# Causal attention in a fused graph and expert kernel: softmax sums of every key tile by products on TensorE, a ring of four tiles of exponentials, the inverse in halves, a later output product and unscaled router rows

## The diff under test

- Every key tile is summed by products with ones on TensorE, in its own slot, right behind its value products. GpSimd's addition of pairs is gone.
- The ring of exponential tiles has four buffers in place of seven.
- The inverse of the sums is taken by VectorE in two halves of 128 columns, in slots 1 and 2 of the next block; the product with it is GpSimd's.
- The output product comes in slot 5 in place of slot 2 (in the last slot, where a block has fewer), VectorE's addition one slot later and behind the row maxima of its slot, the statistics of the block in slot 7 in place of slot 4.
- The router's rows are turned unscaled, and the inverse root is multiplied onto the logits; VectorE's pass over the rows is gone.
- The masks of the diagonal tiles are products of 128 columns for each head in place of up to 256.

```diff
@@ -20,7 +20,7 @@
 TP = NT * P
 NH, NKV, HD = 4, 2, 32
-EBUF = 7
+EBUF = 4
 NE = 8
...
@@ -181,8 +179,7 @@
         h_bytes = H1[:, :, :].rearrange("p t c -> p (t c)")
-        E = ([tmp[:, 1024 * k:1024 * k + 1024] for k in range(4)]
-             + [h_bytes[:, 1280 + 1024 * k:2304 + 1024 * k] for k in range(2)] + [E_last[:, :]])
+        E = [tmp[:, 1024 * k:1024 * k + 1024] for k in range(EBUF)]
         sl = [tmp[:, 768 * k:768 * k + 768] for k in range(2)]
...
@@ -306,36 +304,28 @@
             return ps[:, (0, 1, 7)[a % 3], :]
+        def out_slot(i):
+
+            return min(5, slots(i) - 1)
+
+        def outs_from(b):
+
+            return tile_number(b + 1, out_slot(b + 1)) + 2
+
         def pair_number(i, k):
-            return tile_number(i, k) + max(0, i - 1) + (1 if i > 0 and k > 3 else 0)
+            n = tile_number(i, k)
+            return n + sum(outs_from(b) <= n for b in range(LAST))
         def out_number(b):
-            return pair_number(b + 1, 3) + 1 if b + 1 < NB else tile_number(NB, 0) + LAST
-
-        def summed_at(i, p):
-
-            return min(2 * p + 4, slots(i) - 1)
-
-        def sums_up_to(i):
-
-            return i * (i + 3) // 2
-
-        def sum_number(i, k):
-
-            return sums_up_to(i) + (k // 2 if k < 2 * i else i + k - 2 * i)
-
-        def sum_of_tile(n):
-
-            i = next(i for i in range(NB) if n < tile_number(i + 1, 0))
-            return sum_number(i, n - tile_number(i, 0))
+            return outs_from(b) + b if b < LAST else tile_number(NB, 0) + LAST
         def score_banks(r):
             return ps[:, 2 + r % 2 * 2:4 + r % 2 * 2, :]
         def stats_slot(i):
-            return min(4, slots(i) - 1)
+            return min(7, slots(i) - 1)
...
@@ -549,16 +539,10 @@
-            def pair_sum(i, p):
-
-                n = tile_number(i, 2 * p)
-                pool.wait_ge(e_ready, n + 2)
-                pool.wait_ge(pv_done, n + 1)
-                both, more = E[n % EBUF], E[(n + 1) % EBUF]
-                if p == 0:
-                    both = both.rearrange("p (a q) -> p a q", q=BT)[:, :, P:BT]
-                    more = more[:, 0:2 * BT].rearrange("p (a q) -> p a q", q=P)
-                pool.tensor_tensor(both, both, more, ALU.add).then_inc(e_paired, 1)
+            def normal_values(b):
+
+                pool.wait_ge(ot_inverse, 2 * (b + 1))
+                pool.tensor_tensor(OT[:, 0:BT], OT[:, 0:BT], OT[:, BT:2 * BT], ALU.mult).then_inc(ot_normal, 1)
...
@@ -636,12 +620,13 @@
             for i in range(NB):
                 for k in range(slots(i)):
-                    if k % 2 == 1 and k < 2 * i:
-                        pair_sum(i, k // 2)
+                    if i > 0 and k == 3:
+                        normal_values(i - 1)
                     n = tile_number(i, k)
                     if weight_of(n):
                         low_half(n)
                     routing_along(n)
+            normal_values(LAST)
             place_rows(LATER)
...
@@ -779,7 +764,7 @@
                 act.wait_ge(s_ready, n + 1)
                 if n >= EBUF:
-                    act.wait_ge(e_summed, sum_of_tile(n - EBUF) + 1)
+                    act.wait_ge(e_summed, n + 1 - EBUF)
                 pair = score_banks(pair_number(i, k))
...
@@ -1105,11 +1090,11 @@
                 dve.sem_inc(negm_done, 1)
-            def normal_values(b):
+            def inverse_sums(b, t):
                 dve.wait_ge(ot_ready, b + 1)
-                link(dve.reciprocal(OT[:, BT:2 * BT], OT[:, BT:2 * BT]))
-                dve.tensor_tensor(OT[:, 0:BT], OT[:, 0:BT], OT[:, BT:2 * BT], ALU.mult).then_inc(ot_normal, 1)
+                part = OT[:, BT + t * P:BT + (t + 1) * P]
+                dve.reciprocal(part, part).then_inc(ot_inverse, 1)
...
@@ -1151,11 +1136,6 @@
                 dve.wait_ge(roots_ready, g + 1)
-            def rms_normalized(b):
-                wait(dve, turned, P4N + b)
-                dve.tensor_tensor(nb_[:, :, :], U[:, 2 * b:2 * b + 2, :],
-                                  rows(RSTD[:, 2 * b:2 * b + 2], C), ALU.mult).then_inc(norm_ready, 1)
-
             def weighted_turn(b):
...
@@ -1169,8 +1149,9 @@
                 nonlocal a_seen
                 dve.wait_ge(a_ready, a_seen + 1)
-                link(dve.tensor_copy(LG[:, 2 * b:2 * b + 2, :],
-                                     row_bank(a_seen)[:, 0:2 * NE].rearrange("p (t e) -> p t e", t=2)))
+                link(dve.tensor_tensor(LG[:, 2 * b:2 * b + 2, :],
+                                       row_bank(a_seen)[:, 0:2 * NE].rearrange("p (t e) -> p t e", t=2),
+                                       rows(RSTD[:, 2 * b:2 * b + 2], NE), ALU.mult))
                 dve.sem_inc(lg_kept, 1)
...
@@ -1305,26 +1283,26 @@
                 for k in range(slots(i)):
                     n = tile_number(i, k)
-                    if i > 0 and k == 3:
-                        add_output(i - 1)
                     for b, f, last in row_fills(n):
                         row_max(b, *fill_of(b, f))
                         if last:
                             block_max()
                     for b in last_filled(n - 1):
                         negated_max(b)
-                    if i > 0 and k == 1:
-                        normal_values(i - 1)
+                    if i > 0 and k in (1, 2):
+                        inverse_sums(i - 1, k - 1)
+                    if i > 0 and k == min(out_slot(i) + 1, slots(i) - 1):
+                        add_output(i - 1)
                     if i > 0 and k == stats_slot(i):
                         out_moments(i - 1)
                     routing_along(n)
-            normal_values(LAST)
+            for t in range(2):
+                inverse_sums(LAST, t)
             add_output(LAST)
             out_moments(LAST)
             mean_squares(LATER)
+            weighted_turn(LAST)
             inverse_roots(LATER)
-            rms_normalized(LAST)
-            weighted_turn(LAST)
             keep_logits(LAST)
...
@@ -1487,14 +1465,15 @@
                 diagonal = j == b
                 keys = P if diagonal and t == 0 else BT
-                if diagonal:
-                    pe.matmul(bank[:, 0:2 * keys], ident16,
-                              maskA[:, t, :].rearrange("p (h k) -> p h k", h=2)[:, :, 0:keys],
-                              start=True, stop=False, skip_group_check=True)
                 for h in range(2):
                     ins = pe.matmul(bank[:, h * keys:(h + 1) * keys], Qs[:, b, 2 * g + h, t * P:(t + 1) * P],
-                                    Ks[:, g, j * BT:j * BT + keys], start=not diagonal, stop=True,
+                                    Ks[:, g, j * BT:j * BT + keys], start=h == 0 or not diagonal, stop=not diagonal,
                                     skip_group_check=True)
+                if diagonal:
+                    late = slice(keys - P, keys)
+                    ins = pe.matmul(bank[:, 0:2 * keys].rearrange("p (h k) -> p h k", h=2)[:, :, late], ident16,
+                                    maskA[:, t, :].rearrange("p (h k) -> p h k", h=2)[:, :, late],
+                                    start=False, stop=True, skip_group_check=True)
                 ins.then_inc(a_ready, 1)
...
@@ -1527,8 +1506,8 @@
                                     Qs[:, i, 2 * g:2 * g + 2, q0:BT], start=True, stop=k >= 2)
                     if k < 2:
-                        ins = pe.matmul(out_, ident16,
-                                        maskB[:, u, :].rearrange("p (h q) -> p h q", h=2)[:, :, q0:BT],
+                        ins = pe.matmul(out_.rearrange("p (h q) -> p h q", h=2)[:, :, 0:P], ident16,
+                                        maskB[:, u, :].rearrange("p (h q) -> p h q", h=2)[:, :, q0:q0 + P],
                                         start=False, stop=True)
...
@@ -1550,8 +1529,6 @@
                 n = tile_number(i, k)
-                if k < 2 * i:
-                    pe.wait_ge(e_paired, i * (i - 1) // 2 + k // 2 + 1)
                 q0 = P if k == 1 else 0
...
@@ -1579,10 +1556,10 @@
                 nonlocal a_filled
-                pe.wait_ge(norm_ready, P4N + b + 1)
+                pe.wait_ge(out_step, b + 1)
                 wait(pe, rows_read, a_filled - 2)
                 for t in range(2):
-                    ins = pe.transpose(row_bank(a_filled)[:, t * P:(t + 1) * P], nb_[:, t, :], ident)
+                    ins = pe.transpose(row_bank(a_filled)[:, t * P:(t + 1) * P], U[:, 2 * b + t, :], ident)
                 ins.then_inc(a_ready, 1)
...
@@ -1661,12 +1638,8 @@
                     routing_along(n)
                     values(i, k)
-                    for p in range(i):
-                        if summed_at(i, p) == k:
-                            sums(i, 2 * p)
-                    if k >= 2 * i:
-                        sums(i, k)
-                    if i > 0 and k == 2:
+                    sums(i, k)
+                    if i > 0 and k == out_slot(i):
```

(12 more changed lines are left out.)

## What the kernel has to compute

```python
# stage 1 (not touched): graph attention over a 3327 x 3327 adjacency -> x
h = rmsnorm(x, ln1_w)
q = (h @ wq.T).reshape(1, N, 4, 32)          # 4 heads of 32
k = (h @ wk.T).reshape(1, N, 2, 32)          # 2 key heads, each used by 2 heads
v = (h @ wv.T).reshape(1, N, 2, 32)
q, k = rope(q), rope(k)
scores = einsum('bhtd,bhsd->bhts', q, k) / sqrt(32)
scores = where(causal, scores, -1e30)
att = softmax(scores, axis=-1)
x = x + einsum('bhts,bhsd->bhtd', att, v).reshape(1, N, 128) @ wo.T
flat = rmsnorm(x, ln2_w)
probs = softmax(flat @ router_w.T)           # 8 experts
tp, ti = top_k(probs, 2)
# stage 3 (not touched): each token through its 2 experts, weighted, added to x
```

## Baseline

| | before |
|---|---|
| median of 3 executions | 1004.18 us (1004.18 to 1009.08) |
| the profiled execution, its own time | 1007.19 us |
| its span, first to last instruction | 1004.6 us |
| TensorE matmul busy (PE) | 821.2 us, 82% |
| weight load busy (PEld) | 541.5 us, 54% |
| VectorE busy (DVE) | 771.5 us, 77% |
| ScalarE busy (ACT) | 542.2 us, 54% |
| GpSimd busy (POOL) | 425.6 us, 42% |
| mean granted clock of TensorE | 0.913 of full speed |
| chain that ended last, by engine | PE 38%, DVE 37%, issue 14%, POOL 6% |

### Its profile

One profiled execution on the slowest core, in us unless ns is written; L12 is line 12 of the kernel. 1 busy time (PEld: TensorE's weight loads), 2 busy tenths in 40 slices (PEclk: granted clock), 3 DMA queues, 4 the chain that ended last, 5 costly groups with the idle time before them and its releaser, 6 DMA issues.

```text
span 1004.6 us, 21316 instructions
## 1 busy us (share of the span) xinstructions
PE 821.2 (82%) x7672; PEld 541.5 (54%) x7672; DVE 771.5 (77%) x1525; ACT 542.2 (54%) x841; POOL 425.6 (42%) x366
## 2 busy tenths in 40 slices
PE   3679999999988788888787788878977783699990
PEld 2458888888876534444343344433432221488880
DVE  6879999999995478788868787888786344377773
ACT  2458888888876424464543244534544653366650
POOL 3410000000004701276388578557547774167762
PEclk9789999999999879899899799998997986799995
DMA  9203544636432359999100000000000000222215
GB/s 324 100 1 138 223 187 167 244 137 236 175 136 43 87 185 157 152 151 146 51 1 2 17 23 27 1 4 26 7 1 6 18 12 1 54 77 68 76 57 204
DMA packets 57632, 93.44 MB, mean 93 GB/s; under 512 B 4748, under 2 KB 49000, under 8 KB 53690
## 3 DMA queue, kind: packets, MB, share of 16 engines
q1 hardware_dynamic: 53754, 85.20, 31.7%
q0 software_dynamic: 3776, 6.88, 2.0%
HBM read 63.60 MB, written 24.27 MB: 87 GB/s over the span
## 4 chain that ended last, share of the span: by engine, by line
PE 38%; DVE 37%; issue 14%; POOL 6%; ACT 2%; DMA 2%; SPq 0%; DVEq 0%; POOLq 0%; ACTq 0%
DVE cm L1084 8%; PE ps L1545 6%; PE ps L1705 6%; PE ps L1527 6%; DVE U L979 6%; PE ps L1495 5%; DVE tmp L972 5%; PE ps L1558 3%; PE ps L1717 3%; DVE OT L1111 2%; DVE OT L1112 2%; POOL slot_outs L655 1%; PE ps L1416 1%; POOL tmp L538 1%; POOL half_bytes L542 1%
## 5 line engine op out<-in xcount | busy, mean ns | idle before, releaser
L1084 DVE TENSOR_REDUCE cm<-ps 128x2 f32<-128x512 f32 (+1 forms) x364 | 223.0, 665 | 69.5 <-PE ps L1495 68.5
L787 ACT ACTIVATE tmp<-ps 128x1024 f32<-128x1024 f32 (+1 forms) x104 | 101.4, 978 | 123.1 <-PE ps L1527 93.6
L1416 PE MATMUL ps<-half_bytes 128*128 128x256 f16 x1014 | 140.5, 276 | 1.4 <-DVE half_bytes L944 1.4
L1429 PE MATMUL ps<-Qs,U 128*128 128x257 f16 x676 | 131.8, 275 | 4.5 <-DVE U L979 2.8
L1495 PE MATMUL ps<-Ks,Qs 128*128 128x256 f16 (+1 forms) x728 | 119.6, 288 | 11.5 <-DVE cm L1084 11.5
L538 POOL TENSOR_TENSOR tmp<-tmp 128x512 f32<-128x512 f32 x13 | 16.5, 1266 | 253.5 <-DVE tmp L1065 253.5
L1431 PE MATMUL ps<-Qs,U 128*128 128x129 f16 x676 | 122.5, 221 | 0.0
L1527 PE MATMUL ps<-Qs,Ks 128*128 128x512 f16 (+1 forms) x364 | 120.3, 405 | 1.2 <-DVEq L1106 1.2
L708 ACT ACTIVATE tmp<-ps 128x512 f32<-128x512 f32 x169 | 100.9, 597 | 33.9 <-PE ps L1416 33.2
L972 DVE SCALAR_TENSOR_TENSOR tmp<-adj_bytes,tmp 128x512 f32<-128x512 int32 x169 | 115.4, 683 | 3.8 <-ACT tmp L708 3.1
L979 DVE TENSOR_TENSOR U<-tmp,U 128x512 f16<-128x512 f32 x169 | 115.3, 682 | 0.1
(11 more groups left out here) (179 smaller groups left out, 1402.8 us busy)
## 6 DMA issues: line engine op xcount, KB each, us to landing
adj_bytes<-in_adj SPq DMA_DIRECT2D x26, 1664.0 KB, 10.2
slot_rows<-blank SPq DMA_DIRECT2D x6, 2405.0 KB, 41.8
half_bytes<-in_w SPq DMA_DIRECT2D x3, 1536.0 KB, 9.9
Qs<-slot_rows SPq DMA_DIRECT2D x33, 130.0 KB, 2.2
adj_bytes<-in_rope SPq DMA_DIRECT2D x1, 3328.0 KB, 11.7
Qs<-half_bytes SPq DMA_DIRECT2D x24, 64.0 KB, 2.0
slot_outs<-Qs POOLq DMA_INDIRECT x66, 2.7
X<-in_x SPq DMA_DIRECT2D x2, 512.0 KB, 7.6
```

The costliest lines, as they stand in the source:

```text
L787: act.activation(dst, pair, ACT.Exp, scale=SCALE).then_inc(e_ready, 1)
L1084: dve.tensor_reduce(cm[:, t, 2 * g:2 * g + 2, j:j + 1].rearrange("p h j -> p (h j)"), row_bank(a_seen)[:, 0:2 * keys].rearrange("p (h k) - ...
L1416: ins = pe.matmul(ps[:, m % GRING, w * BT:(w + 1) * BT], qa[:, 0, jt * P:(jt + 1) * P], ka[:, 1, i * BT:(i + 1) * BT], start=(k == 0), sto ...
L1429: pe.matmul(bank[:, 0:HW16], Gh[m % GRING][:, at:at + P], H16[:, 2 * j + w, :], start=(j == 0 and w == 0), stop=False, skip_group_check=True)
```

## A guess before measuring

The prediction took TensorE to set the pace in the attention stage. Its terms, 37 - 28 - 9 - 5 - 8 - 3 + 2 = -14 us, gave 990 us, with 976 to 1006 as the range.

## On the chip

Faster: a run takes 4.6% less time than it did.

The changed kernel takes 959.35 us (median of 4, 956.82 to 960.7) against 1004.18 us; the ratio is 0.954, 95% interval 0.951 to 0.958. The forecast was 990 us with 976 to 1006 as the range: the direction was right, the gain of 45 us is three times the 14 us forecast.

What follows compares the result with a forecast made beforehand.

Steps and rivals of the forecast that it cites:

- The step that failed: Attention, GpSimd's pair sums: TensorE seldom waited for them, so their end itself was to give nothing.
- A term of -8 us: VectorE relieved of 22 us of products, and granted clock nearer to 1 with fewer holes in TensorE's work: -8 us, an estimate.
- Its opening: Attention stage: TensorE sets the pace, since between 700 and 716 us the chain of waits runs almost wholly over its matmuls.
- +37 us for 78 more sums: Attention on TensorE: 182 key-tile sums in place of 104, 0.43 us each, 33.5 us more, about +37 us at the granted clock.
- -28 us for the later output product: Three slots later, TensorE's 31.5 us wait for VectorE's inverse and product vanishes except in the short first blocks: -28 us.
- +2 us: Attention: a new wait of the scores for the output's addition, which now follows the row maxima of its slot: +2 us.
- -9 us for the router rows: Turn of the router rows: its 9.0 us wait for the normalized rows goes: -9 us.
- -5 us for the masks: Diagonal mask products of 512 columns (0.21 us each) halve: 52 x 0.1 us = -5 us.
- The -3 us behind the last block: After the last attention block, the shorter inverse and the missing normalization give -3 us.
- The way to the other side: Attention: output product waits become waits for VectorE's row maxima, only half of 37 us returns, about 1016 us; slower 0.11.

## Review

### Why the prediction had the direction right and the size wrong

**The cause of the gain.** It is the end of GpSimd's additions of pairs, and the reason is VectorE, not the sums. With only the sums changed in the kernel before (every key tile summed on TensorE, no addition on GpSimd) it took 955.5 us of 1004 to 1006, the whole gain of the change. With the same sums and GpSimd still adding as many buffers of the same shape that nobody reads, it took 1006.4 us. So the additions themselves cost 51 us of this kernel, by their mere running. That run had a ring of four in place of seven, but the changed kernel has the ring of four too. In the run with only the sums changed VectorE was busy 723.3 us, in the one with the unread additions 775.0 us, with the same operations. The chain of work that ended last, from 372 us to the last output product, lies 95 us on VectorE and 290 us on TensorE without the additions, and 155 and 287 us with them (summed over its pieces). With the additions put back into the changed kernel it took 984.6 us against 959.35, 25 us more with 78 sums less.

How they cost it is seen in the trace of before (timeline, 638 to 656 us, VectorE's normalization of router rows beside GpSimd's addition):

```profile
638.34 2.35 POOL L561 TENSOR_TENSOR H<-H,E_last 128x1024 f32<-128x1024 f32 x1 [4.31 <-ACT E_last L787]
...
638.62 2.35 DVE L1156 TENSOR_TENSOR nb<-U,stat 128x256 f32<-128x256 f32 x1
...
641.02 0.44 PE L1585 MATMUL ps<-tab,nb 128*128 128x128 f32 x2 [1.10 <-DVE nb L1156]
...
651.95 0.42 DVE L1156 TENSOR_TENSOR nb<-U,stat 128x256 f32<-128x256 f32 x1 [0.24 <-DVE LG L1172]
```

One and the same operation takes 2.35 us when a GpSimd addition is under way (it ends 0.28 us after that addition does) and 0.42 us at 651.95 us, where none is (a shorter operation of GpSimd begins 0.12 us after it), and TensorE waits for it, 1.10 us in the row shown. The product for the output did the same, because TensorE's values of slot 2 release the addition of the block's second pair about when VectorE comes to that product. Nine of the thirteen products took over 1 us; all nine overlap such an addition and end 0.28 to 0.29 us after it; the other four took 0.42 to 0.43 us (timeline of before, 724 to 736 us):

```profile
731.44 2.34 POOL L561 TENSOR_TENSOR tmp<-tmp 128x1024 f32<-128x1024 f32 x1 [1.86 <-PE ps L1545]
731.93 2.12 DVE L1112 TENSOR_TENSOR OT<-OT 128x256 f32<-128x256 f32 x1
...
734.11 0.71 PE L1569 MATMUL ps<-small,OT 128*128 128x128 f32 x4 [2.85 <-DVE OT L1112]
```

The Trainium skill, "SBUF — State Buffer", section "SBUF: two separate sides", says that VectorE and GpSimd arbitrate for a shared pair of ports to the SBUF (the main on-chip memory), which an operation of VectorE with two SBUF inputs needs too, as an exclusive lock for a whole instruction. This case's traces agree: with the additions 2169 and 1103 ns, without them 570 and 562 ns, and one-input reductions unchanged at 684 and 686 ns. In one point they differ: an operation of VectorE that began during one addition did not come next, but was held until the end of up to three further additions that began after it (the last part has the rows). There the measurement decides.

**The step that failed.** It is the term that was put at nothing. The prediction said that TensorE seldom waited for the pair additions (right: 1.9 us in all in the waits of TensorE, 0.8 + 0.6 + 0.5), "so their end itself gives nothing". It looked only for who waits for GpSimd's result. The cost was in the length of VectorE's operations, and it was booked under VectorE: the 1.72 us of the product were taken as the price of the work, although the trace has a 128x256 addition of VectorE with one input in the PSUM (TensorE's output memory) at 407 ns, and the product's own shortest time is 424 ns with a median of 2124. A term of -8 us stood for VectorE's relief and the clock together; the additions were worth 51 us. Its opening, that TensorE sets the pace in the attention, was read from 16 us of the chain: from 372 to 839 us the chain of before lies 233 us on TensorE, but also 179 us on VectorE and 20 us on GpSimd.

**+37 us for 78 more sums: wrong in this place.** Their 0.43 us each are real TensorE time, but with the additions running they hardly lengthened the kernel. In the kernel before with every tile summed on TensorE and the additions kept running unread, the time rose by no more than 1.5 us (1006.44 against 1004.91 of the kernel before in the same runs; interval 0.0% to 0.3%): TensorE was busy 15 us more, while its wait for the output product fell from 31.5 to 24.9 us and its time at half clock, from 372 us to the last output product, from 77.9 to 51.2 us. How the 33 us were absorbed was not separated further, and no run shows what the 78 sums cost where there are no additions.

**-28 us for the later output product: the wait was read rightly, the remedy was not the one that counted.** The wait fell from 31.5 to 3.9 us. But with the product put back into its early slot, whole and on VectorE, the changed kernel took 953.9 us, 5 us less than with the late one. Without the additions the early product is waited for only 9.6 us, and the late one has prices of its own: 4.0 us of waits of the scores for the output's addition, which the prediction had (+2 us), and the weights below.

**-9 us for the router rows, -5 us for the masks.** The wait for the normalized rows went as said (9.0 us to nothing), but the end of the additions alone cut it to 5.9 us, so that much of the 9 us belonged to the additions, whose end was put at nothing. The masks were not tried alone. The -3 us behind the last block did not come: from the last copy of values and sums to the end it is 169.4 us before and 169.1 us after.

**The clock.** Expected was a granted clock nearer to 1, and it rose from 0.913 to 0.950 over the span. In the kernel before, TensorE waited at nine output products for one of the long products of VectorE, and at eight of the nine a half-clock stretch begins within 1.2 us of the end of the wait (waits of 3.59 and 2.85 us end at 685.1 and 734.1 us, half clock begins at 683.9 and 735.1 us). Filling those waits with useless products, nothing else changed, made the kernel 8.5 us faster (997.1 us), with 30 us less at half clock. Without the additions the same 8296 matmuls took 816.2 us of TensorE's time in place of 836.3, with 6.8 us at half clock in the attention in place of 51.2, and TensorE's waits for VectorE between 370 and 860 us fell from 61.9 to 32.0 us. By this account some 20 of the 51 us came as shorter matmuls and the larger part as shorter waits; this is an estimate from the traces, as no run held the clock fixed. The clock follows from the same cause.

**What the change could not cash in.** With the other parts of the change the attention reaches key tile 46 earlier: ScalarE wants the third set of expert weights at 471.6 us, and the load lands at 482.6 us, behind six writes of blank rows in the same queue: 11.0 us of wait, 9.0 us of it passed to TensorE. With the load ahead of the last such write the changed kernel took 948.9 us. So all parts beside the sums are worth up to 6.6 us (955.5 to 948.9, and the kernel with the sums alone still held a wait of 2.4 us for this load), and the order of the loads took more than that away: as the change stands, its median is 4 us above that of its first part alone (959.4 against 955.5; the intervals of the two ratios overlap).

The way to the other side that the prediction named, that waits for VectorE's row maxima take the place of the others (1016 us), did not come: TensorE's waits ahead of the row products for them fell from 10.7 to 3.6 us.

### What to carry to other kernels

Ask of an engine's work not only who waits for its result but whose operations are longer while it runs: compare the shortest and the median duration of one and the same operation, and look at what GpSimd does under the long ones. Work moved from GpSimd to a TensorE that is already busy most of the time can pay when it frees VectorE's operations with two SBUF inputs. And when a stage gets faster, look for the transfer that its former pace had covered.

### What the runs showed of the hardware that was not expected

A VectorE operation with two SBUF inputs can be passed over by several GpSimd operations in a row: a 128x2 addition took 7.47 us across four back-to-back GpSimd additions of 2.3 to 2.4 us each, three of which began after it; the same shape took 0.16 us afterwards. In the kernel before the same operation took 4.44 us across two of them:

```profile
790.91 2.39 POOL L561 TENSOR_TENSOR H<-H 128x1024 f32<-128x1024 f32 x1
...
791.20 4.44 DVE L886 TENSOR_TENSOR stat<-st 128x2 f32<-128x2 f32 x1
793.23 2.38 POOL L561 TENSOR_TENSOR E_last<-E_last,tmp 128x1024 f32<-128x1024 f32 x1
...
796.26 0.16 DVE L890 TENSOR_TENSOR stat<-st 128x2 f32<-128x2 f32 x1
```

Nor is it two-input operations alone: a cast of 128x4 numbers with one input took 1.98 us beside such an addition and ended 0.02 us after it (before, at 772.09 us), against 0.17 us without one.

And work without a use can make a kernel faster: twelve unused products ahead of each wait for the output product took the time from 1005.7 to 997.1 us, with 30 us less at half clock.
